# The first sum stage of a graph network: flat scans instead of one scan per feature, and one counting matmul for both keys of a column

**Trace summary.** The page is one execution under the profiler, slowest core; times in us unless marked ns, Lnnn a source line. Parts: engine busy times, 40 slices in busy tenths (PEclk is TensorE's granted clock), DMA queues, the critical chain, the costliest instruction groups (busy, mean ns, idle before and its releaser), DMA issues. The chain is left out here.

```text
span 21356.2 us, 101258 instructions
## 1 busy us (share of the span) xinstructions
PE 4265.0 (20%) x22758; PEld 3239.2 (15%) x22758; DVE 9976.7 (47%) x15135; ACT 5096.7 (24%) x5039; POOL 12294.2 (58%) x12292
## 2 busy tenths in 40 slices
PE   1222224343434311111111112111121111100000
PEld 1111113333333200000000001111111000000000
DVE  4454446343434362233212224555554555567776
ACT  0110001111111002222233332433331333334442
POOL 4444442434343417776666666555547777677776
PEclk6555556676767655555555555555555555555555
DMA  1111111111111151111111112222222222234443
GB/s 60 41 37 37 37 37 55 40 47 40 47 41 46 36 228 51 53 53 53 48 51 54 53 50 77 95 90 94 90 87 61 79 78 78 65 117 141 141 140 111
DMA packets 583005, 1517.09 MB, mean 71 GB/s; under 512 B 276152, under 2 KB 276685, under 8 KB 539138
## 3 DMA queue, kind: packets, MB, share of 16 engines
q1 hardware_dynamic: 188414, 1028.89, 12.9%
q0 software_dynamic: 392160, 467.91, 9.0%
q10 hardware_dynamic: 2068, 16.12, 0.2%
HBM read 714.46 MB, written 803.57 MB: 71 GB/s over the span
## 5 line engine op out<-in xcount | busy, mean ns | idle before, releaser
L926 POOL DMA_INDIRECT rows<-tab,idx x6656 | 6846.7, 1029 | 3077.9 <-issue 2187.1
L572 POOL DMA_INDIRECT moved_rows<-recs,sidx x1664 | 1617.2, 972 | 2347.0 <-DVE sidx L687 1848.7
L926 POOL DMA_INDIRECT rows<-in_x,idx x1664 | 1588.5, 955 | 1690.3 <-DMA idx<-src_d 1190.8
L926 POOL DMA_INDIRECT rows<-sums,idx x1664 | 1614.4, 970 | 702.4 <-issue 651.9
L1056 DVE TENSOR_REDUCE small<-SQ 128x16 f32<-128x1024 f32 x156 | 191.3, 1226 | 3470.8 <-ACT SQ L1036 2273.5
L989 PE MATMUL dist_ps<-dist_w,a3T 65*128 65x512 f32 x416 | 392.7, 1099 | 3930.8 <-issue 2082.5
L656 DVE CUSTOM_DVE_ANT_0 junk<-pV,ohh 128x98 f32<-128x98 f32 x1664 | 425.3, 256 | 1381.9 <-remote 1105.7
L321 DVE TENSOR_TENSOR oh_dl<-dig_dl,held 128x2048 bf16<-128x2048 uint16 (+1 forms) x104 | 237.7, 2286 | 1483.1 <-remote 1286.9
L609 ACT ACTIVATE place<-pP 128x98 f32<-128x98 f32 x832 | 210.3, 253 | 2947.8 <-remote 1471.4
L1031 ACT ACTIVATE yT<-dist_ps 128x512 f32<-128x512 f32 x208 | 124.1, 597 | 3224.2 <-PE dist_ps L1000 2435.0
L1780 PE MATMUL lg<-bd_fcr,attrT 128*128 128x128 f32 x1664 | 410.8, 423 | 2362.0 <-ACT attrT L1800 1360.3
(11 more groups left out here) (466 smaller groups left out, 20159.5 us busy)
## 6 DMA issues: line engine op xcount, KB each, us to landing
sums<-DN SPq DMA_DIRECT2D x128, 1664.0 KB
rows<-tab,idx POOLq DMA_INDIRECT x6656
spread<-zeros SPq DMA_DIRECT2D x52, 1040.0 KB
own<-spread SPq DMA_DIRECT2D x26, 2080.0 KB
sums<-rows SPq DMA_DIRECT2D x26, 2048.0 KB
dists<-Y SPq DMA_DIRECT2D x104, 512.0 KB, 2.7
recs<-sums SPq DMA_DIRECT2D x26, 2048.0 KB
sums<-OUT SPq DMA_DIRECT2D x26, 2048.0 KB
```

Of the source, the lines that this page charges most:

```text
L572: pool.indirect_dma_start(moved_rows if fill else rec, bass.IndirectOffsetOnAxis(ap=idx[b][:, j:j + 1], axis=0), recs[b][:, j, :], None).t ...
L926: pool.indirect_dma_start(rows[b][:, j, :], None, table, bass.IndirectOffsetOnAxis(ap=idx[b][:, j:j + 1], axis=0)).then_inc(rows_in[b], 16)
```

**Starting point.**

- time, median of 3 runs: 21339.81 us (21326.83 to 21344.93)
- profiled execution: time, span: 21358.2 us, 21356.2 us
- GpSimd busy: 12294.2 us (58% of the span)
- VectorE busy: 9976.7 us (47%)
- ScalarE busy: 5096.7 us (24%)
- TensorE matmuls busy: 4265.0 us (20%)
- gathers of the first sum stage, first to last start: 58.7 to 3331.6 us
- one counting one-hot of 128x2048, 128x1568: 2.29 us, 1.78 us
- 64 scans of one chunk in the first sum stage: 15.57 us
- mean of one chunk, first stage and "conv1d": 4.42 us, 7.44 us

**Reference program.**

```python
xt = x @ W
e = B_inv[:, None] * segment_sum(xt[node_idx], edge_idx, ...)      # node_idx = src, edge_idx = dst
out = D_inv[:, None] * segment_sum(e[edge_idx], node_idx, ...)
```

**Modification.** The first sum stage goes over to `sum_flat`, which gets the counting too; `sum_pass` is dropped. A key is cut in 8 low and 6 high bits (256 by 49) instead of 7 and 7 (128 by 98). The high digits of both keys of a column stand side by side (98 weights), the low ones too (512 columns), so one matmul counts both; the two blocks off the diagonal are thrown away. At the end four matmuls with selection matrices bring the 49 by 256 blocks into the old form of 98 by 128. A group is 8 columns. On VectorE half of a chunk's groups come between the two halves of the distances, the other half after the mean; on TensorE the counting comes after both halves of the distances. The buffers of the masks now share their space with the buffers of the scans, so the pass begins its scans after the edge weights are written.

```diff
-    KC = 16
+    KC = 8
+    LW = 2 * P
+    HW = HI // 2
...
-        def dve(self, dve, i, b):
-            for k in range(T // KC):
+        def dve(self, dve, i, b, groups=range(T // KC)):
+            for k in groups:
                 n = (i * 2 + b) * (T // KC) + k
                 if not (isinstance(n, int) and n < 2):
                     dve.wait_ge(self.used, n - 1)
-                for d, oh in self.oh[k % 2].items():
-                    w = oh.shape[2]
-                    v = self.dig[d][:, bass.ds(n * KC, KC)].unsqueeze(2).to_broadcast([P, KC, w])
-                    u = self.iota[:, 0:w].unsqueeze(1).to_broadcast([P, KC, w])
-                    t = dve.tensor_tensor(oh[:, :, :], v, u, ALU.is_equal)
+                for dig, oh, w in ((self.low, self.oh_low, LW), (self.high, self.oh_high, HW)):
+                    v = dig[:, :, bass.ds(n * KC, KC)].rearrange("p o t -> p t o").unsqueeze(3).to_broadcast([P, KC, 2, w])
+                    u = self.iota[:, 0:w].unsqueeze(1).unsqueeze(1).to_broadcast([P, KC, 2, w])
+                    t = dve.tensor_tensor(oh[k % 2][:, :, :, :], v, u, ALU.is_equal)
                 t.then_inc(self.ready, 1)
...
                 for t in range(KC):
-                    for o in "ds":
-                        oh = self.oh[k % 2]
-                        last = pe.matmul(self.H[o][0:HI, :], oh[o + "h"][:, t, :], oh[o + "l"][:, t, :],
-                                         start=False, stop=False, skip_group_check=True)
+                    high, low = (oh[k % 2][:, t, :, :].rearrange("p o w -> p (o w)") for oh in (self.oh_high, self.oh_low))
+                    last = pe.matmul(self.H[0:2 * HW, :], high, low, start=False, stop=False, skip_group_check=True)
                 last.then_inc(self.used, 1)
 
-        def pe_end(self, pe):
+        def pe_end(self, pe, both, parts):
+            pe.matmul(self.H[:, :], self.zb[:, 0:P], self.zb[:, :], start=False, stop=True, skip_group_check=True).then_inc(self.done, 1)
+            pe.wait_ge(self.const, 10)
+            pe.wait_ge(self.done, 2)
+            for n, o in enumerate("ds"):
+                for b in range(2):
+                    last = pe.matmul(parts[:, n, :], self.rows_of[o, b][:, :], both[:, n * LW + b * P:n * LW + (b + 1) * P],
+                                     start=b == 0, stop=b == 1)
+            last.then_inc(self.done, 1)
...
     @phase
-    def sum_pass(name, o, idx_arr, table, to, last, first, per, mean=False, hist=None, beside=()):
...
-    def sum_flat(name, o, idx_arr, table, to, last, first, mean=False):
+    def sum_flat(name, o, idx_arr, table, to, last, first, mean=False, hist=None, beside=()):
...
                 def step(i, b):
                     dist.pe_first(pe, i, b, 0)
                     dist.pe_second(pe, i, b, 0)
+                    if cnt:
+                        cnt.pe(pe, i, b)
...
             def _(dve):
                 dist.start(dve)
+                for w in written:
+                    dve.wait_ge(w, 16)
...
                     dist.dve(dve, i, b, 0, 0)
+                    if cnt:
+                        cnt.dve(dve, i, b, range(0, T // KC // 2))
                     dist.dve(dve, i, b, 0, 1)
...
                         dve.tensor_tensor(OUT[:, :, :], sums_by_edge, w, ALU.mult).then_inc(out_made, 1)
+                    if cnt:
+                        cnt.dve(dve, i, b, range(T // KC // 2, T // KC))
...
-        sum_pass("conv0d", "d", src_in, x_in, sums, last, 0, 1, mean=True, hist=hist, beside=[masks_d])
+        sum_flat("conv0d", "d", src_in, x_in, sums, last, 0, mean=True, hist=hist, beside=[masks_d])
```

More of the change, by code:

```diff
@@ L282, in __init__ @@
             self.tmp = alloc(c, "key_tmp", [P, NT], I32)
[L283 to L286, removed]
+            self.low, self.high = (alloc(c, f"digits_{n}", [P, 2, NT], BF16) for n in ("low", "high"))
+            self.oh_low = [alloc(c, f"oh_low{z}", [P, KC, 2, LW], BF16) for z in range(2)]
+            self.oh_high = [alloc(c, f"oh_high{z}", [P, KC, 2, HW], BF16) for z in range(2)]
+            self.iota_i = alloc(c, "iota_i", [P, LW], I32)
+            self.iota_b = alloc(c, "iota", [P, LW], U16)
             self.iota_p = iota
             self.iota = self.iota_b[:, :] if iota is None else iota.bitcast(U16)
-            self.H = {o: ps(c, f"H_{o}", [P, P])[:, :] for o in "ds"}
-            self.zb = alloc(c, "zb", [P, P], BF16)
+            self.H = ps(c, "H", [P, 2 * LW])
+            self.zb = alloc(c, "zb", [P, 2 * LW], BF16)
+            self.rows_of = {(o, b): alloc(c, f"rows_of_{o}{b}", [P, P]) for o in "ds" for b in range(2)}
         def load(self, act, src, dst):
@@ L297, in consts, with selections @@
             pool.memset(self.zb[:, :], 0.0).then_inc(self.const, 1)
-            pool.iota(self.iota_i[:, :], pattern=[[1, P]], base=0, channel_multiplier=0).then_inc(self.const, 1)
+            pool.iota(self.iota_i[:, :], pattern=[[1, LW]], base=0, channel_multiplier=0).then_inc(self.const, 1)
+        def selections(self, pool):
+            for t in self.rows_of.values():
+                pool.memset(t[:, :], 0.0).then_inc(self.const, 1)
+            pool.wait_ge(self.const, 6)
+            for (o, b), t in self.rows_of.items():
+                pool.affine_select(out=t[:, :], in_=t[:, :], compare_op=ALU.not_equal, fill=1.0,
+                                   base=b - (2 * HW if o == "s" else 0), pattern=[[-1, P]], channel_multiplier=2).then_inc(self.const, 1)
         def digits(self, dve, link):
@@ L305, in digits @@
                 link(dve.tensor_copy(self.iota_p, self.iota_b[:, :].bitcast(I32)))
-            for o in "ds":
[L307 to L310, removed]
-        def dve(self, dve, i, b):
-            for k in range(T // KC):
+            for n, o in enumerate("ds"):
+                link(dve.tensor_scalar(self.tmp[:, :], self.raw[o][:, :], LW - 1, None, ALU.bitwise_and))
+                link(dve.tensor_copy(self.low[:, n, :], self.tmp[:, :]))
+                link(dve.tensor_scalar(self.tmp[:, :], self.raw[o][:, :], 8, None, ALU.logical_shift_right))
+                link(dve.tensor_copy(self.high[:, n, :], self.tmp[:, :]))
+        def dve(self, dve, i, b, groups=range(T // KC)):
+            for k in groups:
                 n = (i * 2 + b) * (T // KC) + k
@@ L325, in pe_begin @@
             pe.wait_ge(self.const, 2)
-            for o in "ds":
-                pe.matmul(self.H[o], self.zb[:, :], self.zb[:, :], start=True, stop=False, skip_group_check=True)
+            pe.matmul(self.H[:, :], self.zb[:, 0:P], self.zb[:, :], start=True, stop=False, skip_group_check=True)
         def pe(self, pe, i, b):
@@ L333, in pe, with dve_end @@
                 for t in range(KC):
-                    for o in "ds":
-                        oh = self.oh[k % 2]
-                        last = pe.matmul(self.H[o][0:HI, :], oh[o + "h"][:, t, :], oh[o + "l"][:, t, :],
-                                         start=False, stop=False, skip_group_check=True)
+                    high, low = (oh[k % 2][:, t, :, :].rearrange("p o w -> p (o w)") for oh in (self.oh_high, self.oh_low))
+                    last = pe.matmul(self.H[0:2 * HW, :], high, low, start=False, stop=False, skip_group_check=True)
                 last.then_inc(self.used, 1)
-        def pe_end(self, pe):
+        def pe_end(self, pe, both, parts):
+            pe.matmul(self.H[:, :], self.zb[:, 0:P], self.zb[:, :], start=False, stop=True, skip_group_check=True).then_inc(self.done, 1)
+            pe.wait_ge(self.const, 10)
+            pe.wait_ge(self.done, 2)
+            for n, o in enumerate("ds"):
+                for b in range(2):
+                    last = pe.matmul(parts[:, n, :], self.rows_of[o, b][:, :], both[:, n * LW + b * P:n * LW + (b + 1) * P],
+                                     start=b == 0, stop=b == 1)
+            last.then_inc(self.done, 1)
+        def dve_end(self, dve, link, both, parts):
             for o in "ds":
-                last = pe.matmul(self.H[o], self.zb[:, :], self.zb[:, :], start=False, stop=True, skip_group_check=True)
-            last.then_inc(self.done, 1)
-        def dve_end(self, dve, link):
+                link(dve.memset(self.hist[o][:, :], 0.0))
             dve.wait_ge(self.done, 1)
-            for o in "ds":
-                link(dve.tensor_copy(self.hist[o][:, :], self.H[o]))
+            link(dve.tensor_copy(both, self.H[:, :]))
+            dve.sem_inc(self.done, 1)
+            dve.wait_ge(self.done, 3)
+            for n, o in enumerate("ds"):
+                link(dve.tensor_copy(self.hist[o][0:HI, :], parts[0:HI, n, :]))
     @phase
@@ L354, in count_edges @@
             cnt = Counting(c, hist)
+            both, parts = alloc(c, "both", [P, 2 * LW]), ps(c, "parts", [P, 2, P])
             @block.scalar
@@ L362, in _ @@
                 cnt.consts(pool)
+                cnt.selections(pool)
             @block.tensor
@@ L367, in _ @@
                 pairs(pe, lambda i, b: cnt.pe(pe, i, b))
```

(101 more changed lines are left out.)

**Effect.** New time over old: 1.013, so slower.

With the change the kernel takes 21,615.78 us (median of 6, 21,600.34 to 21,629.23) against 21,342.37 us (median of 6): 273 us more, a ratio of 1.013 (95% interval 1.0117 to 1.0144). The profiled execution has a span of 21,615.6 us.

What follows compares the result with a forecast made beforehand. The prediction took each chunk's serial loop, 80 us of gathers plus a 60 to 70 us pause, as the bound: 17 us more in 26 chunks (442 us) plus some 20 for setup and final split, forecast 21,790 us, range 21,000 to 22,150.

Steps and rivals of the forecast that it cites:

- the direction: Whole kernel: slower with chance 0.61, faster by over 0.2% with 0.34, within 0.2% with 0.05.
- A chunk is 80 us of gathers and a pause, and the change lengthens the pause: First sum stage: about 80 us of gathers per chunk, then a pause of 49.28 us, estimated to become 60 to 70.
- The row copy, scans and mean precede the next index load, and both distance halves precede the copy: First sum stage, long form: ScalarE finishes both distance halves before the row copy; copy, scans and mean precede the index load.
- A chunk of about 143 us, 17 more, 442 us in all: First sum stage: 80 us of gathers plus a 60 to 70 us pause, about 143 per chunk; 26 x 17 = 442 us.
- Some 20 us for setup and the final split: Outside the regular chunks: some 20 us more for setup and the final split.
- TensorE gets too few instructions during the gathers, 57 of the 194 it needs: First sum stage: under 80 us of gathers TensorE gets about 57 (estimated as 80/1.4) of 194 needed instructions.
- VectorE's one-hots grow from 32.5 to 44 us a chunk: First sum stage: VectorE makes about twice the low one-hot elements per key, about 44 us a chunk instead of 32.5.
- The opposite case, VectorE keeps pace and a chunk falls to 112 us: First sum stage: fewer TensorE instructions let VectorE keep pace; chunk about 112 us, kernel 20,980; faster by over 0.2%: 0.34.

**Why the prediction was right, and where it was off.**

The prediction said slower, 21,790 us in a range of 21,000 to 22,150; the kernel took 21,616, 273 us more than before. The range would have held a kernel 340 us faster as well, so it is the direction that the forecast got right. The main cause: a chunk of the first sum stage is 80 us of gathers and then a pause until the next index load, and the pause grew from 49.3 to 59.8 us. The largest new part is the 9.3 us from VectorE's end of the second distance half until ScalarE has done its GELU, made the mask and copied the rows, one after the other; the old form copied no rows. One-hots in the pause take 10.4 us instead of 7.8, the mean 7.5 instead of 4.3, the second half of the distances with the way to the next gather 13.4 instead of 10.7, and the scans give back 7.0 (9.1 instead of 16.1). Where the copy alone was moved ahead of the second distance half, to run beside the one-hots, the pause fell to 51.0 us and the kernel to 21,408 us: that reordering gave back 208 of the 273 us.

Point by point:

- *A chunk is 80 us of gathers and a pause, and the change lengthens the pause.* Right. The gathers kept their 80 us, the idle time between them grew by 226.5 us.
- *The row copy, scans and mean precede the next index load, and both distance halves precede the copy.* Right, and it is the step that carried the forecast. With the new counting in the old form, where no copy stands before the scans, the kernel took 21,319 us, 0.1% less than before.
- *A chunk of about 143 us, 17 more, 442 us in all.* Mis-sized: 139.6 us against 128.9, so 10.7 more in a regular period and 235 us in 22 of them. The 126 us taken for a chunk before was an average over the stage; the regular period was 128.9. The pause was put at 60 to 70 us and came to 59.8. That it came so near is in part luck, since the reason given for it, a starved TensorE, did not hold (below). Added up, 442 and 20 us on 21,340 make 21,802, not 21,790.
- *Some 20 us for setup and the final split.* Mis-sized: the start was 5.5 us earlier, and the end 55 us later. From the last gather's start to the next scans it takes 37 us instead of 19 (18 more), from these to the last chunk's scans, where no gathers run, 93.3 instead of 70.9 (22 more), and from there to the histograms 42 instead of 27 (15 more), since four one-hot groups (21 us) still follow the last mean.
- *TensorE gets too few instructions during the gathers, 57 of the 194 it needs.* Wrong. During one chunk's gathers (1528.5 to 1608.3) TensorE ran 77 matmuls and 75 weight loads, and in the kernel before, during 80 us of gathers, 67 of each: the one instruction per 1.4 us, from which the 57 came, holds there only for the later part of the gathers. In the changed kernel TensorE did two groups, 16 counting matmuls, in 4.27 us while gathers were being issued, and then idled for lack of one-hots. The late engines were ScalarE, which idled 26.0, 10.6 and 19.0 us around the second distance step, and VectorE, which waited 51.3 us for its third group. With the gathers of that stage replaced by one plain load of the same bytes these became 4.2, 0.3, 4.2 and 4.2 us, a chunk took 92.4 us, and the kernel 20,477 (one run). That the loop is slowed by the gathers was right; the engine named was not.
- *VectorE's one-hots grow from 32.5 to 44 us a chunk.* Right in size (918.6 + 200.7 us in 26 chunks, 43), but that is not what the change pays for: with the same new counting in the old form the kernel lost nothing. What matters is when they are made. Groups of 8 columns in two buffers hold 16 columns where groups of 16 held 32, so half of the first four groups wait for TensorE until the pause. The long form with the old counting, and its groups of 16, had no one-hots in the pause (53.0 us) and took 21,443 us, 173 less than the changed kernel. The group size alone was not varied.
- *The opposite case, VectorE keeps pace and a chunk falls to 112 us.* It did not come: in the old form, with half the counting matmuls, the kernel took 0.1% less. In the long form the loop waited for ScalarE's late distance steps and row copy, and TensorE for them and for one-hots.

The two partial repairs overlap: either the copy runs beside the one-hots, or the one-hots are not there. Both remove one of two pieces in series (208 and 173 us), and they were not tried together, so their sum is not known. Some 65 to 100 us of loss is left with either.

Making the one-hots later is no free way out. With all eight groups after the mean the kernel took 21,978 us, because the next chunk's distances then began too far into the gathers and fell into the pause (73.9 us); with two before and six after, 21,545 us.

**What to carry to other kernels.**

When two engines alternate in a stage, write the stage's pause as a sum of steps from the timeline, and ask of each step which other engine stands still beside it: here one reordering of the row copy on an engine that was idle gave back 208 us, and halving the matmuls in the old form 0.1%. Buffers are counted in work, not in pieces: groups of half the size in the same number of buffers cut by half what can be made ahead. And an engine's free time beside a run of small gathers is worth less than it looks; chains of short steps across engines are better placed where no gathers run, or in the first third of them, where steps here came on time.

**What the runs showed of the hardware.**

While GpSimd issues gathers (one per 1.25 us), ScalarE and VectorE can start steps long after what they wait for is done. With all one-hots after the mean, ScalarE took a transposed tile 32 us after TensorE had made it, 8 us after the last gather; in the changed kernel an idle time of 26.00 us stands before the same ScalarE step in two chunks one after the other. With one plain load of as many bytes per chunk it is 4.16 us. That run had neither the issuing of gathers nor traffic beside these steps, so which of the two delays the others was not settled.

The late starts do not begin with the first gather. In the changed kernel, where a chunk's gathers begin at 1528.48, ScalarE's step at 1560.00 still comes 1.4 us after the work before it, and the step at 1586.60 comes 22 us after TensorE's matmuls that it needs (1562.65 + 2.08):

```profile
1560.00 0.60 ACT L1053 ACTIVATE yT<-dist_ps 128x512 f32<-128x512 f32 x1 [1.36 <-PE dist_ps L1022]
...
1562.65 2.08 PE L1029 MATMUL dist_ps<-bd_d,yT 128*128 128x128 f32 x8
...
1586.60 0.60 ACT L1055 ACTIVATE Y<-dist_ps 128x512 f32<-128x512 f32 x1 [26.00 <-remote]
```

In the kernel before, with gathers from 1578.83, counting matmuls run about 0.1 us apart until 1604.61 and 1.4 to 2.8 us apart from 1607.38, 29 us after the first gather:

```profile
1604.61 0.31 PE L336 MATMUL H_s<-oh_sl,oh_sh 128*98 128x128 bf16 x1
1605.27 0.27 PE L336 MATMUL H_d<-oh_dl,oh_dh 128*98 128x128 bf16 x1 [0.35 <-issue]
1607.38 0.26 PE L336 MATMUL H_s<-oh_sl,oh_sh 128*98 128x128 bf16 x1 [1.84 <-issue]
```

Why the first part goes undisturbed was not looked into. In ten chunks of the changed kernel (918 to 2175 us) the idle time before the last late step of ScalarE was 17.6, 18.3, 19.0, 19.7, 20.4 or 21.1 us, so it comes in steps of 0.7 us; what such a step is stays open too.

Fetching of instructions can be looked at. The queues of the two kernels between 1000 and 3000 us, packets, MB and share; of the changed kernel:

```profile
## 3 DMA queue, kind: packets, MB, share of 16 engines
q0 software_dynamic: 29842, 30.62, 6.9%
q1 hardware_dynamic: 8064, 37.51, 4.6%
```

and of the kernel before:

```profile
q14 instruction: 40, 0.33, 0.1%
```

In the changed kernel the trace shows no packet of an instruction queue there, with the late starts as long as shown, so in that kernel they are no fetches that these queues show. In the kernel before, where a counting instruction came every 1.4 us in the later part of the gathers, there were 40 such packets; whether they are its cause is open.

The Trainium skill, page "Runtime: NRT & Kernel Launch", section "Instruction fetch mechanics", says that a taken branch whose target is not among the two pages held must fetch before it goes on. The trace of the changed kernel, with loops and no packet of instructions in 14 chunks, shows that this does not explain these waits.
